# Value products on four column strips, and the causal mask of the key scores moved to GpSimd

### What is the reference?

```python
# stage 1, patched attention (tokens attend inside their patch)
dots = jnp.einsum('brhsd,brhtd->brhst', q, k) * scale
attn = jax.nn.softmax(dots, axis=-1)
out = jnp.einsum('brhst,brhtd->brhsd', attn, v)
...
# stage 4, causal attention with relative positions
scores = jnp.einsum('bhqd,bhkd->bhqk', Qh, Kh)
scores = (scores + jnp.einsum('bhqd,qkd->bhqk', Qh, rel_k)) / scale
causal = jnp.tril(jnp.ones((S, S), dtype=bool))
scores = jnp.where(causal[None, None], scores, jnp.asarray(-1000000000.0, scores.dtype))
attn = jax.nn.softmax(scores, axis=-1)
out = jnp.einsum('bhqk,bhkd->bhqd', attn, Vh)
out = out + jnp.einsum('bhqk,qkd->bhqd', attn, rel_v)
```

### What was edited?

Two things. First, a head's number is 4c + r. Before, a value product of head (c, r) wrote to the 32 partitions of strip r at columns of c, with r of two values in one unit, so that neighbouring products alternated between two column strips of the array. After, it writes to strip c at columns of r, and the loops are exchanged, so that neighbouring products go over four strips. `finish` reads the bank in the new order of heads. Second, in the causal stage the key scores are computed without the mask products; GpSimd sets the exponentials at masked positions to zero in place after ScalarE has written them, for the four diagonal units of a batch, and the value products of these units wait for it. The query scores keep their mask.

```diff
+        self.masked = Tally(net, "attn_masked", sum(2 for qt, kt in self.pairs if qt == kt)) if rel else None
...
         def finish(n, qt, chain):
-            pv = net.bank[6 + qt].rearrange("p (h s) -> p h s", s=VS)
+            pv = net.bank[6 + qt].rearrange("p (r c s) -> p c r s", r=CH, s=VS)
             den = net.den[:, qt, :]
-            chain.then_wait(v.tensor_tensor(den, pv[:, :, HD], net.spsum[:, qt, :], ALU.add))
+            chain.then_wait(v.tensor_tensor(den.rearrange("p (c r) -> p c r", r=CH), pv[:, :, :, HD],
+                                            net.spsum[:, qt, :].rearrange("p (c r) -> p c r", r=CH), ALU.add))
             chain.then_wait(v.reciprocal(den, den))
-            o = net.att[:, qt, :].rearrange("p (h d) -> p h d", d=HD)
-            src = pv[:, :, 0:HD]
+            heads = lambda rows: rows.rearrange("p (c r d) -> p c r d", r=CH, d=HD)
+            o = heads(net.att[:, qt, :])
+            src = pv[:, :, :, 0:HD]
...
     def gpsimd(self, pool):
...
             g.tensor_tensor(xt, xt, self.w["bias"].unsqueeze(1).to_broadcast([P, TPB, D]),
                             ALU.add).then_inc(self.biased.sem, 1)
+            for i, (qt, kt, u) in enumerate(self.units if self.rel else ()):
+                if qt == kt:
+                    pool.wait_ge(self.exps.sem, self.exps.at(n, i + 1))
+                    part = net.pT[:, i % 2, :, :].rearrange("p r (c q) -> p (r c) q", c=CH)
+                    g.affine_select(out=part, in_=part, compare_op=ALU.is_ge, fill=0.0, base=-2,
+                                    pattern=[[0, 2 * CH], [1, P]],
+                                    channel_multiplier=-1).then_inc(self.masked.sem, 1)
...
         def key_scores(n, b, i):
-            score(1, net.kT[:, b, kt], net.qTm[:, qt], u, w["maskT"] if kt == qt else None).then_inc(self.b_scored.sem, 1)
+            score(1, net.kT[:, b, kt], net.qTm[:, qt], u, None).then_inc(self.b_scored.sem, 1)
...
         def values(n, b, i):
             pe.wait_ge(self.exps.sem, self.exps.at(n, i + 1))
-            first = all((t, half) != (qt, u) for t, _, half in self.units[:i])
-            for c in range(CH):
-                for r in range(2 * u, 2 * u + 2):
-
-                    ins = mm(net.bank[6 + qt][VS * r:VS * (r + 1), c * P:(c + 1) * P], net.vaug[:, kt, CH * c + r, :],
-                             net.pT[:, i % 2, r % 2, c * P:(c + 1) * P], start=(first and c == 0),
-                             stop=(kt == qt and c == CH - 1), skip_group_check=True)
+            if self.rel and qt == kt:
+                pe.wait_ge(self.masked.sem, self.masked.at(n, sum(1 for q, k, _ in self.units[:i + 1] if q == k)))
+            first = all(t != qt for t, _, _ in self.units[:i])
+            for r in range(2 * u, 2 * u + 2):
+                for c in range(CH):
+
+                    ins = mm(net.bank[6 + qt][VS * c:VS * (c + 1), r * P:(r + 1) * P], net.vaug[:, kt, CH * c + r, :],
+                             net.pT[:, i % 2, r % 2, c * P:(c + 1) * P], start=(first and r == 0),
+                             stop=(kt == qt and r == CH - 1), skip_group_check=True)
             ins.then_inc(self.pv.sem, 1)
```

More of the change, by code:

```diff
@@ L1654, in finish @@
             dve.wait_ge(self.pv_tokens.sem, self.pv_tokens.at(n, qt + 1))
-            pv = net.bank[6 + qt].rearrange("p (h s) -> p h s", s=VS)
+            pv = net.bank[6 + qt].rearrange("p (r c s) -> p c r s", r=CH, s=VS)
             den = net.den[:, qt, :]
-            chain.then_wait(v.tensor_tensor(den, pv[:, :, HD], net.spsum[:, qt, :], ALU.add))
+            chain.then_wait(v.tensor_tensor(den.rearrange("p (c r) -> p c r", r=CH), pv[:, :, :, HD],
+                                            net.spsum[:, qt, :].rearrange("p (c r) -> p c r", r=CH), ALU.add))
             chain.then_wait(v.reciprocal(den, den))
-            o = net.att[:, qt, :].rearrange("p (h d) -> p h d", d=HD)
-            src = pv[:, :, 0:HD]
+            heads = lambda rows: rows.rearrange("p (c r d) -> p c r d", r=CH, d=HD)
+            o = heads(net.att[:, qt, :])
+            src = pv[:, :, :, 0:HD]
             if self.rel:
-                chain.then_wait(v.tensor_tensor(o, src, net.prod2[:, qt, 0, :].rearrange("p (h d) -> p h d", d=HD),
-                                                ALU.add))
+                chain.then_wait(v.tensor_tensor(o, src, heads(net.prod2[:, qt, 0, :]), ALU.add))
                 src = o
-            v.tensor_tensor(o, src, den.unsqueeze(2).to_broadcast([P, H, HD]),
-                            ALU.mult).then_inc(self.attended.sem, 1)
+            share = den.rearrange("p (c r) -> p c r", r=CH).unsqueeze(3).to_broadcast([P, CH, CH, HD])
+            v.tensor_tensor(o, src, share, ALU.mult).then_inc(self.attended.sem, 1)
         def add(n):
@@ L1777, in gpsimd @@
         self.biased.prime(pool)
+        if self.rel:
+            self.masked.prime(pool)
         self.spread.gpsimd(pool)
```

### What does the profiler show before the change?

The page is one execution under the profiler, slowest core; times in us unless marked ns, Lnnn a source line. Parts: engine busy times, 40 slices in busy tenths (PEclk is TensorE's granted clock), DMA queues, the critical chain, the costliest instruction groups (busy, mean ns, idle before and its releaser), DMA issues.

```text
span 1041.0 us, 20788 instructions
## 1 busy us (share of the span) xinstructions
PE 923.8 (89%) x7495; PEld 756.7 (73%) x7495; DVE 634.0 (61%) x1852; ACT 431.7 (41%) x839; POOL 308.1 (30%) x391
## 2 busy tenths in 40 slices
PE   2799958999979999799999937999999869999996
PEld 1688836778758788688888824666676657988885
DVE  5686545567666877684444357777777458544444
ACT  1333314577634336324555401444444433355552
POOL 5582001002405256206665301000000010366631
PEclk9999975899979999799999966999999978999998
DMA  7800000000000000001111020000000010011113
GB/s 242 267 2 1 2 0 1 1 2 2 1 2 1 2 6 27 11 1 43 44 46 38 15 81 1 1 1 2 1 2 1 1 42 1 24 44 45 47 27 122
DMA packets 27729, 31.20 MB, mean 30 GB/s; under 512 B 5999, under 2 KB 20214, under 8 KB 27632
## 3 DMA queue, kind: packets, MB, share of 16 engines
q1 hardware_dynamic: 22640, 20.55, 6.3%
q0 software_dynamic: 4992, 9.32, 3.4%
HBM read 22.51 MB, written 8.26 MB: 30 GB/s over the span
## 4 chain that ended last, share of the span: by engine, by line
PE 74%; DVE 15%; ACT 4%; issue 3%; DMA 2%; POOL 1%; SPq 0%; DVEq 0%; POOLq 0%; ACTq 0%
PE banks0to L1903 9%; PE bank L1420 8%; PE bank L1977 7%; PE banks0to L823 5%; PE banks0to L1382 5%; PE banks0to L1383 4%; PE bank L1929 4%; PE banks0to L1384 4%; PE banks0to L831 4%; PE bank L1406 4%; PE bank L842 3%; PE bank L1917 3%; PE banks0to L1898 3%; DVE expert_sum L566 2%; PE bank L1986 2%
## 5 line engine op out<-in xcount | busy, mean ns | idle before, releaser
L1090 DVE TENSOR_TENSOR hidden<-silu_gate,banks0to 128x512 f32<-128x512 f32 x110 | 75.6, 687 | 143.6 <-PE banks0to L1384 141.5
L1629 DVE TENSOR_REDUCE score_max<-banks0to 128x8 f32<-128x1024 f32 x80 | 98.0, 1225 | 54.0 <-PE banks0to L1903 51.6
L1836 ACT ACTIVATE normed_T<-banks0to 128x1024 f32<-128x1024 f32 x80 | 81.9, 1024 | 102.2 <-PE banks0to L1903 101.7
L1420 PE MATMUL bank<-l_w,hidden 128*128 (+1 forms) x880 | 117.0, 276 | 2.7 <-ACT hidden L1311 2.7
L1311 ACT COPY hidden<-bank 128x512 f32<-128x512 f32 x110 | 64.6, 588 | 131.7 <-PE bank L1406 131.7
L1420 PEld LDWEIGHTS bank<-l_w,hidden 128*128 128x128 f32 x880 | 109.2, 192 | 13.1 <-ACT hidden L1311 3.6
L1273 POOL DMA_INDIRECT stacks_and_choice<-l_ffn_normed,v_tokens x78 | 75.8, 971 | 109.6 <-DVE v_tokens L1260 85.6
L1285 POOL DMA_INDIRECT l_ffn_results<-normed_T,v_tokens x78 | 78.4, 1006 | 74.1 <-DVE normed_T L1111 43.2
L197 POOL TENSOR_TENSOR ln_rstd<-ln_var_eps,minus_half 128x4 f32<-128x4 f32 x24 | 25.5, 1062 | 235.3 <-DVE ln_var_eps L190 235.3
L566 DVE SCALAR_TENSOR_TENSOR expert_sum<-bank,gate,expert_sum 128x128 f32<-128x128 f32 x224 | 63.0, 343 | 48.5 <-PE bank L842 46.9
L1977 PE MATMUL bank<-normed_T,v_and_one 128*32 128x128 f32 x1280 | 88.0, 281 | 1.0
(11 more groups left out here) (285 smaller groups left out, 1872.3 us busy)
## 6 DMA issues: line engine op xcount, KB each, us to landing
l_w<-in_L_ffn_w_e SPq DMA_DIRECT2D x2, 2048.0 KB, 13.4
stacks_and_choice<-l_ffn_results SPq DMA_DIRECT2D x8, 512.0 KB, 6.2
l_w<-in_L_ffn_w SPq DMA_DIRECT2D x1, 2048.0 KB, 9.9
l_ffn_normed<-stacks_and_choice SPq DMA_DIRECT2D x7, 256.0 KB, 2.3
stacks_and_choice<-l_ffn_normed,v_tokens POOLq DMA_INDIRECT x78, 2.6
l_ffn_results<-normed_T,v_tokens POOLq DMA_INDIRECT x78, 2.3
x_tokens<-in_L_attn_x SPq DMA_DIRECT2D x4, 256.0 KB, 3.8
out_x<-x_tokens SPq DMA_DIRECT2D x4, 256.0 KB, 2.3
```

The source lines that it names most:

```text
L1420: ins = mm(net.bank[5 + i % 2][:, 0:D], net.hiddenT[:, i % 2, f, :], w2, start=(f == 0), stop=(f == FT - 1))
L1629: v.reduce_max(out, net.scores[:, 0].rearrange("p r (c k) -> p r c k", c=CH), AX.X).then_inc(self.amax.sem, 1)
L1836: nc.scalar.activation(net.pT[:, i % 2, :, :], net.scores[:, 1], ACT.Exp).then_inc(self.exps.sem, 1)
```

### How long did it take before?

| what | value |
|---|---|
| time, median of 3 runs | 1049.63 us (1048.8 to 1050.64) |
| the profiled execution: its time, its span | 1042.87 us, 1041.0 us |
| granted TensorE clock, mean over the span | 0.933 |
| TensorE matmuls busy | 923.8 us (89%) |
| VectorE busy | 634.0 us (61%) |
| ScalarE busy | 431.7 us (41%) |
| GpSimd busy | 308.1 us (30%) |
| chain that ended last: TensorE, VectorE, ScalarE, GpSimd | 74%, 15%, 4%, 1% |
| value products (L1977): busy, share of the chain | 88.0 us, 7% |

### What did the forecast say?

The prediction took TensorE to bound both attention stages. From 1049.6 us it subtracted 13 us for the causal batches and 8 us for the patched ones, giving 1029 us, range 1016 to 1044 us.

### What happened to the run time?

The kernel now needs 1.7% more time.

The kernel after takes 1068.12 us as the median of 4 runs (1061.52 to 1073.13); the kernel before, run beside it, 1050.14 us (1048.80 to 1051.48). The ratio is 1.0172, with a 95% interval of 1.0135 to 1.0210: slower by 18 us.

The account below looks back on a forecast made before the run.

Parts of the forecast that it names:

- the sum for a causal batch: Causal stage: 1.7 us from masks plus up to 2.1 us from value products, about 1.6 us kept; 13 us over 8 batches.
- The new waits: Causal batch: TensorE stalls for GpSimd's select of about 1.1 us, 0.6 us hidden by key scores except at the last unit.
- the 2.1 us: Causal batch: the most that value products on four strips would save, at 0.35 us less a unit.
- Four strips side by side: Value products in both attention stages: sixteen records a unit issue in 0.45 us instead of 0.80 us, 0.35 us less.
- The patched batch: Patched attention stage: faster value products save 1.0 us a batch.
- The patched stage as a whole: Patched attention stage, all batches: faster value products save 8 us in all.
- The select's length: Causal stage, GpSimd's pass over 128x1024 values between exponential and value products: about 1.1 us.
- its place: Causal batch: the select stalls TensorE at the second and fifth units, and is not hidden at all at the last.
- Moving the mask: Causal key scores: four masks a batch taken off TensorE's chain, 32 x 0.43 = 14 us over 8 batches.
- The way to slower that was named: Causal stage: select takes 2 us, four strips no faster than two; some 1 us lost a batch, time near 1057 us.

### Why was the prediction wrong?

**The main cause** is TensorE's clock. The change shortened TensorE's part of a causal batch and let it stand still in the middle of the batch, for GpSimd's select (the pass that sets masked exponentials to zero); behind the first such wait, of 0.84 us, the granted clock falls from 2.4 to 1.2 GHz and stays there for some 16 us of each batch (a mean of 0.73 is half clock in 54% of the time). Between 680 and 800 us the mean clock went from 1.00 to 0.73, and a causal batch from 25.3 to 29.4 us. With products of zeros, which change no result, put into TensorE's waits, and everything else as in the change, the clock was 1.00 again, the batch 24.0 us and the kernel 1035.48 us: the fall of the clock costs at least the 32.6 us between that and 1068.12 us, more than the whole 18 us by which the change is slower.

**The step that failed** is the sum for a causal batch: "of 1.7 us from masks and up to 2.1 us from value products a causal batch keeps about 1.6 us". The new waits were seen and priced as delays alone, the rest of the select behind 0.6 us of scores at two units and the whole 1.1 us at the last, but every other row was carried over at the clock it had before: the sum has no term for the clock. The batch lost 4.1 us instead. With the clock held by the products of zeros it gained 25.3 - 24.0 = 1.3 us, near the forecast; so what was missing is a price for a wait on an engine whose clock can fall behind it. That the 1.6 us come out so near is in part luck: the value products gave 1.3 us of the 2.1 us at full clock, as four strips alone show, and masks less waits gave nothing, where about 0.5 us were to be lost.

**Four strips side by side: right.** An estimate of 0.45 us a unit, measured 0.38 us of issue (sixteen weight loads) against 0.80 us. The patched batch, forecast to gain 1.0 us, gained 1.2 us at full clock (15.4 to 14.2 us). The patched stage as a whole, from the addition that closes its first batch to the one that closes its last, gained 4.6 us and not 8: it too lost clock towards its end, 0.66 between 280 and 300 us against 0.91 before. With four strips alone, the masks left on TensorE, the kernel took 1044.67 us, a ratio of 0.9939 (0.9909 to 0.9970); a causal batch at full clock was then 1.3 us shorter, but the mean clock over seven causal batches was 0.86 against 1.00, so that this half, too, pays with clock.

**The select's length: right, its place partly.** About 1.1 us was estimated; the mean was 1.141 us. It was forecast to stall TensorE at the second, fifth and last unit; the chain shows it at the second (0.84 us of waiting, where the select took 1.34 us) and the last (1.36 us).

**Moving the mask: nothing gained even at full clock.** The prediction counted 14 us of mask products as removed from TensorE's path. With the select alone, on two strips, a batch at full clock took 25.3 us, as before; in four strips, 24.1 us at full clock with either way of masking (with the select, this was seen only with products of zeros in the waits). Leaving out the select as well, with the gaps filled, gave 22.6 us at full clock: the mask products are worth about 1.5 us a batch, and the wait for the select takes the same 1.5 us back (24.1 - 22.6).

**The way to slower that was named** (a select of 2 us, and four strips no faster than two) didn't come about. The time of about 1057 us that it gave was nearer to the truth than the forecast, by another road.

**Which part of the change lowers the clock** is shown only in part. The wait for the select is not needed for it: without select and wait the clock was still 0.76 and the kernel took 1056.15 us, with TensorE now standing for VectorE's maxima. Nor is the waiting in total: with two strips TensorE waited 8.4 us in 120 us for the select, against 8.8 us in the whole change, and the clock was 0.99. That comparison is not quite even, since the wait at the second unit, behind which the whole change lost its clock, was 0.59 us with two strips and 0.84 us with four. But when eleven products of zeros a batch ran ahead of the waits, not in them, that wait was 0.59 us with four strips too, and a fall came behind it in each of seven batches; these products left the clock at 0.74 and the kernel at 1100.87 us, so more products in a batch don't help by themselves. And with two strips five of the six waits of 1.37 us at the last unit between 670 and 805 us passed without a fall. Common to the runs with a fall in nearly every batch are four-strip value products and no mask products on the key scores, with gaps that nothing fills. TensorE's idle time doesn't decide it either: in the same 120 us it was 12.4 us with two strips and a clock of 0.99, and 6.9 us without the select and a clock of 0.76. How the chip weighs four narrow products that run at once against a pause isn't settled by these runs; four strips and two with waits of the same length at the same units, and nothing else changed, were not run. The Trainium skill, "TensorE: Matmul & The Clock Gate", section "A second HAM failure mode: psum-queue depth-cycling", tells of a kernel whose TensorE paused briefly between groups of matmuls and went to and fro between the two clocks; the whole change behaves so (0.73), the select with two strips, with about as much waiting, does not between 680 and 800 us (0.99).

### What carries over to other kernels?

When TensorE bounds a stage at full clock, look at what a shortening leaves behind: if it now waits in the middle of the loop for an engine that it used to hide, price the rest of the loop at the lower clock too, not the wait alone. Test it cheaply: put products that change nothing into the waits, and if the kernel gets faster with more work in it, the clock is the loss; then fill the waits with useful work by reordering, or take only the half of the change that gains by itself (here the four strips, 1044.67 us, though they lost some clock too). Work that moves to a slower engine between two steps of a chain is not removed: the 1.5 us of mask products came back as 1.5 us of waiting.

### What did the runs show of the hardware?

Short pauses can stand ahead of a fall of the clock: without the select it fell 0.8 to 2.1 us behind a wait of 0.49 us for VectorE (with one of 0.44 us some 4 us ahead of it), and the next mask products took 1.04 us, where they took 0.59 us earlier in the same batch. Such a pause alone is not enough: with four strips alone TensorE waited 0.54 us at the last unit in each of four batches, and the clock stayed at 1.00.

The spread between executions of one kernel goes with the clock. In 25 runs of the kernel before, beside the first experiments, the six shortest (1042.4 to 1045.5 us) had a mean clock of 0.930 to 0.933, the five longest (1053.8 to 1054.3 us) one of 0.919 to 0.921.

The select over the same 128x1024 values took 1.09 us in most places and 1.34 us at the second unit, where VectorE was rounding queries and keys to float32r beside it. That this rounding is the reason is borne out: with products of zeros ahead of the waits the second unit's select ran beside VectorE's maximum alone and took 1.09 us in every batch, and in the other runs each select that the rounding overlapped took 1.34 us and no other did. VectorE loses, too: its scaling of a tile's 128x128 values by the reciprocal sums (L1668) took 1.16 us beside the select at the last unit, and 0.29 us in the same batch without one.
